# Edge network of a graph kernel: chunked additions of gathered rows, and keys spread by a broadcast DMA

## The edit

The addition of the gathered rows is done by column chunk: one instruction adds 128 columns of all four tiles and signals by itself, and PE waits for each chunk alone. The first chunk moves ahead of the last two low parts of messages in DVE's order; the small pieces (the count column and the 22-column tail) come last. The keys of a group are no longer made by four transpositions in PE from a broadcast column, but loaded by one DMA of 512 integers of `src` broadcast to 128 partitions, 256 KB in SBUF, issued by SyncE behind the edge load. That queue now waits for the selection of the group two back ahead of both loads.

```diff
--- before.py
+++ after.py
@@ -1283,11 +1283,12 @@
             mg = [[alloc(ph, f"u_msg{s}{q}", [P, G, D], f32r) for q in range(2)] for s in range(2)]
             sel = alloc(ph, "u_sel", [P, G, P], f32r)
             cnt = [alloc(ph, f"u_first{s}", [P, G]) for s in range(2)]
+            kb = [alloc(ph, f"u_keys{s}", [P, G * P], i32) for s in range(2)]
             si = [alloc(ph, f"u_row{s}", [P, G], i32) for s in range(2)]
             yo = [alloc(ph, f"u_sums{s}", [P, G, D]) for s in range(2)]
             ed_ld, gath, o_st = sems("u_e_loaded"), sems("u_gathered"), sem("u_out_added")
-            v_init, v_ix, v_kf, v_sum, v_chain = sem("u_init"), sem("u_rows"), sem("u_keys"), sem("u_sum"), sem("u_chain")
-            p_t, p_e, p_m, p_l, p_q, p_c = (sem("u_transposed"), sem("u_e_transposed"), sem("u_keys_spread"),
+            v_init, v_ix, v_sum, v_chain, k_ld = sem("u_init"), sem("u_rows"), sem("u_sum"), sem("u_chain"), sems("u_keys_loaded")
+            p_t, p_e, p_l, p_q, p_c = (sem("u_transposed"), sem("u_e_transposed"), 
                                             sem("u_layer1"), sem("u_layer2"), sem("u_combined"))
             a_hk, a_hm, a_e, a_g, a_mh, a_y = (sem("u_tanh_k"), sem("u_tanh_m"), sem("u_e_high"), sem("u_gate"),
                                                sem("u_msg_high"), sem("u_evacuated"))
@@ -1301,8 +1302,13 @@
                 def _(sp):
                     def body(g, s, i, last):
                         need(sp, p_e, g - 1)
+                        need(sp, v_sel, g - 1)
                         load_rows(sp, ed[s], e128, g, last, ed_ld[s])
+                        n = TAIL_TILES * P + TAIL_ROWS if last else G * P
+                        sp.dma_start(kb[s][:, 0:n], src[bass.ds(g * (G * P), n)].partition_broadcast(P)).then_inc(k_ld[s], 16)
                     groups(sp, body)
+                    for s in range(2):
+                        sp.wait_ge(k_ld[s], 16 * PAIRS)
 
                 @block.gpsimd
                 def _(pool):
@@ -1315,7 +1321,7 @@
 
                     def free(g):
                         pool.wait_ge(v_ix, g + 1)
-                        need(pool, v_sum, g - 1)
+                        need(pool, v_sum, 4 * (g - 1))
                         need(pool, p_t, 4 * (g - 1))
                         pool.sem_inc(turn, 1)
 
@@ -1355,14 +1361,11 @@
 
                     def transposes(g, s, k):
 
-                        if k == 0:
-                            pe.wait_ge(v_sum, g + 1)
+                        pe.wait_ge(v_sum, 4 * g + k + 1)
                         if k == 0:
                             need(pe, v_e, g)
-                        elif k == 1:
-                            need(pe, v_sel, g - 1)
                         else:
-                            pe.wait_ge(v_hk, 4 * g + k - 1)
+                            need(pe, v_hk, 4 * g + k - 1)
                         n = NK[k]
                         a = k * P if k < 3 else TC
                         for j in range(G):
@@ -1419,13 +1422,6 @@
                             for q in range(2):
                                 o = nc.tensor.matmul(acc, sel[:, j, :], mg[s][q][:, j, :], start=(q == 0), stop=(q == 1))
                         o.then_inc(p_c, 1)
-
-                    def spread(g, s):
-                        pe.wait_ge(v_kf, g + 1)
-                        pe.wait_ge(v_hk, 4 * (g + 1 if late(g, 1) else g + 2))
-                        for j in range(G):
-                            o = nc.tensor.transpose(TB[1][:, j * P:(j + 1) * P], kf[s][:, j:j + 1].to_broadcast([P, P]), ident[:])
-                        o.then_inc(p_m, 1)
 
                     def body(g, s, i, last):
                         ahead, r = not late(g, 1), i if s == 0 else i + 1
@@ -1454,7 +1450,6 @@
                         layer2(g, s, 2)
                         gate(g, s, 3)
                         layer2(g, s, 3)
-                        spread(g, s)
                     for k in range(4):
                         transposes(0, 0, k)
                     edges(0, 0, 0, False)
@@ -1544,18 +1539,23 @@
                     def rows(g, s):
                         nc.vector.tensor_copy(ix[s][:], KI[:, :, bass.ds(g * G, G)]).then_inc(v_ix, 1)
 
-                    def add(g, s, i):
-
+                    def add(g, s, k):
+                        a = slice(k * P, (k + 1) * P)
+                        nc.vector.tensor_tensor(pb[s][:, :, a], pb[s][:, :, a], pa[s][:, :, a], ALU.add).then_inc(v_sum, 1)
+
+                    def add_first(g, s, i):
                         dve.wait_ge(gath[s], 32 * G * (i + 1))
+                        add(g, s, 0)
+
+                    def add_rest(g, s):
+                        add(g, s, 1)
+                        add(g, s, 2)
                         need(dve, a_g, 4 * (g - 1))
                         nc.vector.tensor_copy(rc[s][:], pa[s][:, :, F0:F0 + 1])
                         nc.vector.tensor_tensor(
                             pb[s][:, :, TC:SW].rearrange("p t (k w) -> p t k w", k=3)[:, :, :, 0:R0],
                             pb[s][:, :, A0:F0].unsqueeze(2).to_broadcast([P, G, 3, R0]),
-                            pa[s][:, :, A0:F0].unsqueeze(2).to_broadcast([P, G, 3, R0]), ALU.add)
-                        for j in range(G):
-                            o = nc.vector.tensor_tensor(pb[s][:, j, 0:A0], pb[s][:, j, 0:A0], pa[s][:, j, 0:A0], ALU.add)
-                        o.then_inc(v_sum, 1)
+                            pa[s][:, :, A0:F0].unsqueeze(2).to_broadcast([P, G, 3, R0]), ALU.add).then_inc(v_sum, 1)
 
                     def low0(g, s, k):
                         dve.wait_ge(a_hk, 4 * g + k + 1)
@@ -1577,20 +1577,21 @@
                         nc.vector.tensor_tensor(eT[s][1][:], TB[0][:], eT[s][0][:].bitcast(f32), ALU.subtract).then_inc(v_e, 1)
 
                     def keys(g, s):
-                        nc.vector.tensor_copy(kf[s][:], KF[1][:, bass.ds(g * G, G)]).then_inc(v_kf, 1)
-
-                    def select(g, s):
-
-                        dve.wait_ge(p_m, g + 1)
+                        nc.vector.tensor_copy(kf[s][:], KF[1][:, bass.ds(g * G, G)]).then_inc(v_chain, 1)
+
+                    def select(g, s, i):
+                        dve.wait_ge(k_ld[s], 16 * (i + 1))
+                        c.at(base0 + 2 * g + 1)
+                        c.wait()
                         need(dve, p_c, 2 * g)
                         for j in range(G):
-                            o = nc.vector.scalar_tensor_tensor(sel[:, j, :], TB[1][:, j * P:(j + 1) * P], kf[s][:, j:j + 1],
+                            o = nc.vector.scalar_tensor_tensor(sel[:, j, :], kb[s][:, j * P:(j + 1) * P], kf[s][:, j:j + 1],
                                                                upto[:], ALU.is_equal, ALU.mult, accum_out=cnt[s][:, j:j + 1])
                         o.then_inc(v_sel, 1)
 
                     def scatter_rows(g, s):
 
-                        c.at(base0 + g)
+                        c.at(base0 + 2 * g + 1)
                         dve.wait_ge(v_sel, g + 1)
                         need(dve, o_st, 16 * 4 * (g - 1))
                         c.step(nc.vector.tensor_scalar(cnt[s][:], cnt[s][:], 1.5, OOB, ALU.is_gt, ALU.mult))
@@ -1609,7 +1610,7 @@
                     def body(g, s, i, last):
                         ahead = not late(g, 1)
                         if not early(g, 1):
-                            select(g - 1, 1 - s)
+                            select(g - 1, 1 - s, i - 1 if s == 0 else i)
                         low1(g, s, 0)
                         if ahead:
                             low0(g + 1, 1 - s, 0)
@@ -1620,6 +1621,8 @@
                         low1(g, s, 1)
                         if ahead:
                             low0(g + 1, 1 - s, 1)
+                        if late(g, 1):
+                            nc.vector.memset(kb[s][:, TAIL_TILES * P + TAIL_ROWS:], -1)
                         keys(g, s)
                         low1(g, s, 2)
                         if ahead:
@@ -1633,21 +1636,25 @@
                         message(g, s, 2)
                         low_message(g, s, 1)
                         message(g, s, 3)
+                        if not late(g, 2):
+                            add_first(g + 2, s, i + 1)
                         low_message(g, s, 2)
                         low_message(g, s, 3)
                         if not late(g, 2):
-                            add(g + 2, s, i + 1)
+                            add_rest(g + 2, s)
                     dve.wait_ge(v_init, 1)
                     rows(0, 0)
                     rows(1, 1)
-                    add(0, 0, 0)
+                    add_first(0, 0, 0)
+                    add_rest(0, 0)
                     rows(2, 0)
-                    add(1, 1, 0)
+                    add_first(1, 1, 0)
+                    add_rest(1, 1)
                     for k in range(4):
                         low0(0, 0, k)
                     edge_low(0, 0)
```

(2 more changed lines are left out.)

## The program it belongs to

```python
# 50000 nodes x 256, 50000 edges, edge_attr 50000 x 128; src is the edges' sender, dst the receiver
x = _layernorm(x + _L0_gnn_ref(...))                    # attention layer, stages ahead of the change
h = jnp.concatenate([n_embed[senders], n_embed[receivers]], axis=-1)
h = jnp.tanh(h @ W0 + b0)
h = jnp.tanh(h @ W1 + b1)
h = h @ W2 + b2
h = h * (e_embed @ Wg)
return _segment_mean(h, senders, n_embed.shape[0])      # then x = _layernorm(x + this)
```

## The kernel as it stood

| what | value |
|---|---|
| median of 3 runs | 5580.02 us (5572.23 to 5584.04) |
| profiled execution: its time, its span | 5576.73 us, 5575.1 us |
| busy over the span | PE 4359.4 (78%), DVE 3826.6 (69%), POOL 3367.5 (60%), ACT 2757.5 us (49%) |
| busy in 4500 to 4700 us, inside the edge stage | PE 177.26, DVE 126.78, ACT 132.57, POOL 148.67 of 200 us |
| granted TensorE clock there | 0.97 of full speed |
| busy share of the DMA engines there | 0.60, at 125 GB/s |

### Its profile

One profiled execution on the slowest core, in us unless ns is written; L12 is line 12 of the kernel. 1 busy time (PEld: TensorE's weight loads), 2 busy tenths in 40 slices (PEclk: granted clock), 3 DMA queues, 4 the chain that ended last, 5 costly groups with the idle time before them and its releaser, 6 DMA issues. The chain is left out here.

```text
span 5575.1 us, 98301 instructions
## 1 busy us (share of the span) xinstructions
PE 4359.4 (78%) x23300; PEld 3450.8 (62%) x23300; DVE 3826.6 (69%) x12775; ACT 2757.5 (49%) x6177; POOL 3367.5 (60%) x3119
## 2 busy tenths in 40 slices
PE   7999777777757664999999979888888988888300
PEld 5777333333334442899999967777777777777200
DVE  5666777777756665989989846666666666666464
ACT  1222333333323332566666646666666666666375
POOL 1111677777777774555555537777777777777332
PEclk9999888788878887999999989999999999999655
DMA  5666100000047664999999965655555556555397
GB/s 158 201 202 195 21 9 9 9 9 9 9 104 191 191 187 148 334 367 355 366 354 366 353 200 127 127 125 125 127 126 126 125 126 127 125 126 125 88 388 290
DMA packets 721257, 940.50 MB, mean 169 GB/s; under 512 B 179231, under 2 KB 632856, under 8 KB 708704
## 3 DMA queue, kind: packets, MB, share of 16 engines
q0 software_dynamic: 183840, 376.08, 30.0%
q10 hardware_dynamic: 216893, 321.19, 16.0%
q1 hardware_dynamic: 320471, 242.66, 13.8%
HBM read 514.78 MB, written 425.15 MB: 169 GB/s over the span
## 5 line engine op out<-in xcount | busy, mean ns | idle before, releaser
L1189 PE MATMUL bank<-w0r,n_x1T 128*128 128x406 f32 x4704 | 906.3, 352 | 38.0 <-ACT n_pa L1237 36.0
L1189 PEld LDWEIGHTS bank<-w0r,n_x1T 128*128 128x128 f32 x4704 | 870.7, 190 | 61.3 <-ACT n_pa L1237 58.9
L1328 POOL DMA_INDIRECT out_x<-u_sums,u_row x392 | 637.8, 1627 | 286.2 <-issue 186.5
L1381 PE MATMUL bank<-u_h,w1r 128*108 128x512 f32 (+1 forms) x2646 | 729.1, 423 | 0.0
L1065 POOL DMA_INDIRECT n_cg<-CT,n_last x392 | 448.3, 1144 | 177.0 <-issue 95.1
L1381 PEld LDWEIGHTS bank<-u_h,w1r 128*108 128x108 f32 (+1 forms) x2646 | 462.8, 182 | 138.7
L681 POOL DMA_INDIRECT xg<-XP,m_src x392 | 438.2, 1118 | 128.4 <-issue 98.7
L1311 POOL DMA_INDIRECT u_pa<-PA,u_rows x392 | 400.2, 1021 | 171.3 <-issue 111.9
L576 PE MATMUL bank<-table,ohloT 128*128 128x392 f32 x784 | 430.4, 638 | 81.7 <-DVE rank L621 81.5
L1381 PE MATMUL bank<-w2r,u_h 108*128 108x256 f32 x3528 | 480.1, 280 | 0.2 <-DVE u_h L1572 0.2
L520 POOL DMA_INDIRECT DS<-by_dst,rank_int x392 | 387.8, 989 | 121.4 <-issue 112.4
(11 more groups left out here) (258 smaller groups left out, 10063.1 us busy)
## 6 DMA issues: line engine op xcount, KB each, us to landing
PA<-n_pa ACTq DMA_DIRECT2D x98, 816.0 KB, 6.1
PB<-n_pb ACTq DMA_DIRECT2D x98, 812.0 KB, 9.1
XP<-xps POOLq DMA_DIRECT2D x98, 528.0 KB, 4.1
CT<-ct ACTq DMA_DIRECT2D x98, 528.0 KB
n_xp<-XP SPq DMA_DIRECT2D x98, 528.0 KB
xin<-in_x SPq DMA_DIRECT2D x97, 512.0 KB, 4.8
n_x<-in_x SPq DMA_DIRECT2D x97, 512.0 KB, 9.9
out_x<-n_x ACTq DMA_DIRECT2D x97, 512.0 KB, 5.0
```

Of the source, the lines that this page charges most:

```text
L1189: o = nc.tensor.matmul(acc, xT[s][p][:, k, e], w0r[q][:, 2 * half + k, :], start=(n == 0), stop=(n == len(terms) - 1))
L1328: pool.indirect_dma_start(out=out, out_offset=bass.IndirectOffsetOnAxis(ap=si[s][:, j:j + 1], axis=0), in_=yo[s][:, j, :], in_offset=None, ...
L1381: o = nc.tensor.matmul(acc, a[p], b[q], start=(start and n == 0), stop=(stop and n == 2))
```

## Forecast, written ahead of the run

The prediction took GpSimd's scatters and gathers to bound the edge stage. From 5580 us it took 5 us for TensorE's saving and added 10 us for delayed scatter landings: 5585 us, range 5553 to 5638 us.

## Measured

Run time went up by 1.1%.

The changed kernel took 5639.81 us (median of 6 runs, 5634.7 to 5646.96) against 5578.83 us for the kernel before, timed beside it (6 runs): ratio 1.0111, 95% interval 1.0098 to 1.0124. It is slower by 61 us, and the time lies above the predicted range.

A forecast was written before the change was run, and what follows sets the result against it.

The forecast's parts named there:

- GpSimd sets the pace: Edge stage: GpSimd's scatters and gathers, 1082.2 us busy plus 368.6 us idle before them, fill all 1450 us; not TensorE.
- TensorE's saving becomes a wait for gathers: Edge stage: TensorE's saving only lengthens the wait for gathers, save in the last two groups, about 5 us gained.
- The cost of the loads in front of the scatters: Edge stage: the broadcast, estimated 1.3 us on each of 16 engines, delays scatter landings by 0.1 us a group, 10 us.
- The strongest way to slower: Broadcast holds up one scatter in each group by half of its 1.3 us: 64 us, kernel takes 5639 us.
- The chance of slower: Chance that the whole kernel gets slower by over 0.2%: 0.38, against 0.44 for within 0.2%.
- The way to faster: Scatters land sooner once the edge load has moved, cutting the 97 us excess by a third: 43 us, 5537 us.

The follow-up runs named there:

- 5604: Changed kernel with the edge load waiting only for its buffer and the broadcast for the group two back directly behind it: 5604.11 us, ratio 1.0077.
- 5728 us: Changed kernel with the edge load ahead of the wait for the selection, so the next group's edge load went out right after the broadcast: 5728.42 us, ratio 1.0298.

## Review

### Why the prediction was wrong

**The main cause.** The change made SyncE's queue wait for the selection ahead of its loads, the edge load and the broadcast of the keys. That put them 1.1 us behind the start of a scatter in nearly every group (59 of the 69 seen, the other 10 earlier still), and there they delay that scatter's landing by about 1 us, which GpSimd, the engine that sets the pace, waits for. Moving both loads 1.6 us later, with all bytes and instructions kept, brought the ratio to the kernel before from 1.0111 to 1.0003. The additions by chunk with the late edge load and no broadcast took 5610.92 us, and without that wait 5538.44 us: one wait, 72.5 us (the kernel before took 5565.93 us beside them). The broadcast's bytes are not free either, but are the smaller part: with both loads at the later moment the kernel took 5568.6 us, 30 us more than the additions by chunk with the keys spread by TensorE.

**GpSimd sets the pace: right.** Its busy and idle time filled 1450 us before and after, of which only 4.3 and 3.9 us were waits for DVE or ACT, and every run's time goes with the idle time in front of its scatters: the mean is 0.54 us a scatter at 5538 us, 0.59 at 5569, 0.63 for the kernel before at 5566, 0.72 at 5604, 0.74 at 5611, 0.79 for the changed kernel at 5640, 0.86 at 5663, 1.04 at 5728 us (3700 to 5100 us).

**TensorE's saving becomes a wait for gathers: right.** The change was to free TensorE for 2.6 us a group, which would be lost in a longer wait for the gathers. DVE's idle time for the gathers went from 35.3 to 220.5 us in 1450 us, which is from 0.5 to 3.1 us a group. TensorE's own wait for the addition did not shrink (150.5 and 177.0 us). The mean granted clock fell from 0.97 to 0.92.

**The cost of the loads in front of the scatters: this step failed.** The prediction said that GpSimd loses time where the broadcast delays a scatter's landing, and put that at 0.1 us a group, 10 us in all, without a working; 0.67 us a group were measured. It saw that the edge load was issued later and that the broadcast falls together with it, but worked out a price from the broadcast's bytes only, and did not ask when against the scatters the loads go out. That price, 1.3 us on each DMA engine a group, was too high: the queue's packets took 0.7 us more on each engine. The moment decided. In the kernel before the edge load met the bad moment in about a third of the groups (22 of 69 at 1 to 1.5 us); the stall of 1.80 us in front of the scatter at 4509.45 us, which the prediction read from the timeline, was one of these. An edge load went out 1.15 us behind the start of the scatter ahead of it, and it was not asked what stood beside the stall:

```profile
4503.47 1.62 POOL L1328 DMA_INDIRECT out_x<-u_sums,u_row  x1 [0.57 <-issue]
4504.62 0.37 SPq L141 DMA_DIRECT2D u_edge<-in_edge_attr  x1
```

A wait on something that follows the gathers' landing ties the load to GpSimd's beat, so that a chance of one in three becomes nearly each group. Before, (1.46 - 0.56) us lost in 22 of 69 groups are 0.29 us a group; after, (1.57 - 0.53) us in each are 1.04 us: 98 x 0.75 = 73 us; 61 us were measured, and what makes the difference was not looked into.

**The strongest way to slower named the result, its size by luck.** It gave 5639 us, by a broadcast that holds up one scatter in each group by 0.65 us, and the range ended 1 us below that. One scatter a group held up is what happened. But its wait grew by 1.04 us in each group, where 0.29 us a group had been lost before, and the broadcast is not needed for it: the wait ahead of the edge load alone brought 0.9958 to 1.0088, the broadcast in place of the transpositions a further 0.0023, which the intervals do not tell apart (1.0061 to 1.0115 against 1.0098 to 1.0124). Nor is the edge load needed: with the broadcast alone 1.1 us behind the scatter the kernel took 5662.78 us. Either load at that moment is enough, and in the changed kernel's order the two costs do not add up. The chance of slower, 0.38, was below that of no change.

**What the additions by chunk give.** Alone they make the kernel faster, 0.9958. The way to faster in the prediction, scatters that land sooner once the edge load has moved, is what the trace of that run shows: the edge load goes out at a harmless moment in nearly every group, and the idle time put down to late landings falls from 38.8 us in 1450 us to 1.0 us in 1400 us. The third of the groups that had lost 0.9 us no longer do, 98 x 0.32 x 0.9 = 28 us, and 5565.93 - 5538.44 = 27 us were measured, where that way had 43 us. That TensorE, waiting for the gathers, is now tied to GpSimd's beat and the edge load with it, is my reading; no run moved the edge load alone in the kernel before.

The Trainium skill, "DMA: Bandwidth & Descriptors", section "Queues, rings and completion order", says that each DMA engine takes turns between the queues that have work for it, a whole packet from one at a time. The runs agree as far as they go: a load of another queue, issued 1.1 us behind a scatter's start, delays its landing by 0.9 us (edge load) or 1.5 us (broadcast), though the queues' mean share is only 0.59. They don't show the turns themselves. Its section "Anatomy of one DMA — SWDGE (gpsimd) path" puts most of a DMA's fixed 2 us into the receipt of the last write. Here, with no load beside it, a scatter whose issue ended at 4520.10 + 1.62 = 4521.72 us let the next one start at 4524.80 us, 3.1 us later, 1.9 us of gathers in between; the idle time just before a scatter with no load beside it is mostly between 0.30 and 0.67 us. So a landing in such a case takes at most 3.1 us, in which 2 us have room; no run here shows the receipt by itself.

### What to carry to other kernels

When one engine's loop includes the landing of its own DMA, every other DMA has a price that depends on when it goes out, not only on its size: list the loads beside the stalls of that loop before sizing them. A new wait ahead of a load may seem free because the load is still early for its user; check what the awaited thing is tied to, since it can lock the load to the worst moment of every turn. And test a change of two parts apart: here the additions by chunk were worth 0.4%, and the wait that came with the broadcast cost three times that.

### What the runs showed of the hardware

- A 256 KB load issued 1 us behind the start of an indirect scatter of 128 rows delays it by 0.9 us (edge load) or 1.5 us (broadcast); issued 2 us and more behind, neither delays it measurably (next scatter after 0.52 to 0.64 us in the mean). A pair of both is not free there all the same: issued 2.7 us behind one scatter it made the landing of the following scatter 0.3 us later. Nor is it ahead of a scatter: a pair 0.5 us ahead still cost it 0.9 us, an edge load alone there nothing. The broadcast, with a quarter of the packets (770 against 3168 in six groups) and 0.7 us of engine time, disturbs more than the edge load. Why was not tried.
- The order of two loads at that place matters: edge load first 1.56 us of waiting, broadcast first 2.66 us.
- TensorE's granted clock fell to the lower level after an idle stretch. Windows of the changed kernel (busy time of PE, PEld, DVE, ACT, POOL, each with its number of instructions; granted clock; DMA share; GB/s):

```profile
4509.00:4511.80 2.80, 0.00 (x0) 0.00 (x0) 0.70 (x2) 0.61 (x2) 1.91 (x3) 0.81 0.36 116
4511.80:4516.80 5.00, 4.95 (x14) 3.79 (x15) 4.97 (x19) 1.24 (x2) 3.92 (x4) 0.50 0.57 113
...
4531.80:4537.00 5.20, 5.09 (x26) 3.98 (x27) 5.17 (x21) 3.65 (x7) 4.28 (x4) 1.00 0.54 113
```

Behind 3.51 us without a matmul the clock stood at 0.50 (1.2 GHz), and nine matmuls of layer 1 took 4.19 us; behind 1.03 us it stayed at 1.00 (2.4 GHz), and they took 2.34 us. No run tried what the clock cost the kernel; GpSimd, which sets the pace, waited only 3.9 us in 1450 us for ACT and DVE.
